# A graph layer's update phase: the order of its engines, and counts inverted once and spread by TensorE

### Which function is being tuned?

```python
xn = layernorm(x)
# graph network: mean over the edges that end in a node, then two dense layers
s   = segment_sum(relu([xn[row], edge] @ W1 + b1) @ W2 + b2, col)
cnt = segment_sum(1, col)
agg = s / maximum(cnt, 1.0)
h   = relu([xn, agg, u] @ W3 + b3) @ W4 + b4
gnn = layernorm(h + xn) * gamma + beta
# attention without softmax: features of q times sums over all nodes, divided by its norm
y   = A*einsum(qn, qn, kv_mod) + scale**2*einsum(qn, kv) + scale**4*vsum
mix = (y[..., 1:] / y[..., :1]) @ Wproj.T + bproj
x   = x + gnn + mix
# experts: the two best of 16 by a gate, on layernorm(x)
x   = x + ffn(layernorm(x))
```

### What does the change do?

VectorE inverts the counts of all tiles once, before the first one, on 25 partitions: a DMA lays the counts of tile t in partition t of `counts`. For each tile TensorE multiplies a column of the identity, broadcast over 128 columns, with `counts`, which puts tile t's inverse counts on all 128 partitions of a part of PSUM that `mean` reads. Besides, all three engines take the work of a tile in another order.

```diff
+                sp.wait_ge(s["counts_made"], 1)
+                sp.dma_start(counts[0:NT - 1, :], c["acc"][0:1, FB, 0:(NT - 1) * P].rearrange("a (t n) -> a t n", n=P)).then_inc(counts_in, 16)
+                sp.dma_start(counts[NT - 1:NT, 0:LAST], c["acc"][0:1, FB, (NT - 1) * P:N]).then_inc(counts_in, 16)
...
 # TensorE, aggregate(t), behind its products into ps_agg
-                    last.then_inc(s["agg_done"], 1)
+                    pe.wait_ge(s["inverse_made"], 1)
+                    nc.tensor.matmul(ps_inv[:, 0:r], c["ident"][0:NT, t:t + 1].to_broadcast([NT, P]), counts[:, 0:r], start=True, stop=True).then_inc(s["agg_done"], 1)
...
 # TensorE, attend(g, between): between the tail products and the head products
+                    between()
...
 # TensorE, the loop over tiles
                     first_layer(t, 0)
-                    start_inner(t)
+                    first_layer(t, 1)
                     if f is not None:
                         turn_o(f)
-                    first_layer(t, 1)
-                    if f is not None:
-                        project(f)
+                    start_inner(t)
                     if e is not None:
                         count(e)
+
+                    def between():
+                        if f is not None:
+                            project(f)
...
 # ScalarE, the loop over tiles
                     relu(t, 0)
+                    if t == 0:
+                        relu(0, 1)
+                        spread(0, 0)
+                        spread(0, 1)
+                    spread(t + 1, 0)
                     if f is not None:
                         copy_oT(f)
-                    relu(t, 1)
-                    if t == 0:
-                        spread(0, 0)
-                        spread(0, 1)
+                    if t:
+                        relu(t, 1)
+                    spread(t + 1, 1)
                     if f is not None:
                         root2(f)
                         scale_z(f)
-                    spread(t + 1, 0)
-                    spread(t + 1, 1)
...
 # VectorE
-                def invert(t):
+                def invert():
+
+                    dve.wait_ge(counts_in, 32)
+                    nc.vector.tensor_scalar(counts[:, :], counts[:, :], 1.0, None, ALU.max).then_inc(s["setup_step"], 1)
+                    dve.wait_ge(s["setup_step"], 4)
+                    nc.vector.reciprocal(counts[:, :], counts[:, :]).then_inc(s["inverse_made"], 1)
...
-                    link(nc.vector.tensor_scalar(cnt[:, 0:r], c["acc"][:, FB, t * P:t * P + r], 1.0, None, ALU.max))
-                    link(nc.vector.reciprocal(cnt[:, 0:r], cnt[:, 0:r]))
...
-                    nc.vector.tensor_tensor(aggT[t % 2][:, 0:r], aggT[t % 2][:, 0:r], cnt[:, 0:r], ALU.mult).then_inc(s["agg_ready"], 1)
+                    nc.vector.tensor_tensor(aggT[t % 2][:, 0:r], aggT[t % 2][:, 0:r], ps_inv[:, 0:r], ALU.mult).then_inc(s["agg_ready"], 1)
...
 # VectorE, the loop over tiles
-                    end_inner(t)
-                    if t + 1 < NT:
-                        inverse = invert(t + 1)
                     if t == 0:
-                        mean(1, inverse)
+                        end_inner(0)
+                        mean(1)
                         head(0, 0)
                         head(0, 1)
+                    head(t + 1, 0)
+                    if t:
+                        end_inner(t)
                     if f is not None:
                         start_z(f)
                     if e is not None:
                         fill(e)
                     if f is not None:
                         centre_z(f)
-                    head(t + 1, 0)
-                    if 1 <= t and t + 1 < NT:
-                        mean(t + 1, inverse)
                     head(t + 1, 1)
                     if t == NU:
                         end_inner(t + 1)
+                    if 1 <= t and t + 1 < NT:
+                        mean(t + 1)
```

More of the change, by code:

```diff
@@ L1054, in update_phase @@
         oT = [l.sb(f"oT{p}", [P, 2, P]) for p in range(2)]
-        cnt = l.sb("cnt", [P, P])
+        counts = l.sb("counts", [NT, P])
         aggT = [l.sb(f"aggT{p}", [P, P]) for p in range(2)]
@@ L1087, in update_phase @@
         ps_agg = ps_g[:, 0:P]
+        ps_inv = ps_g[:, 2 * P:3 * P]
         s = {k: l.sem(k) for k in (
@@ L1092, in update_phase @@
             "z_ready", "xr_ready", "z_turned", "zT_ready", "gate_done", "gate_read", "routed", "fill_made", "counted", "filled", "row_ready",
-            "row_step", "agg_step", "o_step", "first_step", "route_step", "bias_done")}
+            "row_step", "agg_step", "o_step", "first_step", "route_step", "bias_done", "counts_made", "inverse_made")}
+        counts_in = l.sem("counts_in")
         loaded = [l.sem(f"loaded{p}") for p in range(2)]
@@ L1264, in aggregate @@
                     for k in range(FB):
-                        last = nc.tensor.matmul(ps_agg[:, 0:r], w2[:, k, :], c["acc"][:, k, t * P:t * P + r], start=(k == 0), stop=(k == FB - 1))
-                    last.then_inc(s["agg_done"], 1)
+                        nc.tensor.matmul(ps_agg[:, 0:r], w2[:, k, :], c["acc"][:, k, t * P:t * P + r], start=(k == 0), stop=(k == FB - 1))
+                    pe.wait_ge(s["inverse_made"], 1)
+                    nc.tensor.matmul(ps_inv[:, 0:r], c["ident"][0:NT, t:t + 1].to_broadcast([NT, P]), counts[:, 0:r], start=True, stop=True).then_inc(s["agg_done"], 1)
                 def start_inner(g):
@@ L1275, in start_inner, with attend @@
                     nc.tensor.matmul(ps_i[:, 0:w], c["gram"][:, g % 2, :], plain[p][:, 0:w], start=True, stop=True, skip_group_check=True).then_inc(s["inner_done"], 1)
-                def attend(g):
+                def attend(g, between):
                     p, w = g % 2, width_of(g)
@@ L1282, in attend @@
                         pe.wait_ge(s["o_done"], g - 1)
+                    pe.wait_ge(tail_in[p], loads_of(g, 2 * PER, 2 * PER))
                     for k in range(2):
@@ L1384, in _ @@
                         second_layer(0)
-                        attend(0)
+                        attend(0, between)
                     else:
-                        attend(t)
+                        attend(t, between)
                         if t == NU:
                             start_inner(NU + 1)
-                            attend(NU + 1)
+                            attend(NU + 1, lambda: None)
                         if t + 1 < NT:
@@ L1511, in _, with mean @@
             def _(dve):
-                def invert(t):
-                    r = rows_of(t)
-                    link = Chain(dve, s["agg_step"], t, 3)
-                    link(nc.vector.tensor_scalar(cnt[:, 0:r], c["acc"][:, FB, t * P:t * P + r], 1.0, None, ALU.max))
-                    link(nc.vector.reciprocal(cnt[:, 0:r], cnt[:, 0:r]))
[L1517 to L1521, removed]
+                def invert():
[3 more added lines that the diff above has]
+                    nc.vector.reciprocal(counts[:, :], counts[:, :]).then_inc(s["inverse_made"], 1)
+                def mean(t):
+                    r = rows_of(t)
+                    link = Chain(dve, s["agg_step"], t, 1)
+                    degree = c["acc"][:, FB, t * P:t * P + r]
                     dve.wait_ge(s["agg_done"], t + 1)
-                    link(nc.vector.scalar_tensor_tensor(aggT[t % 2][:, 0:r], counts, b2[:, 0:1], ps_agg[:, 0:r], ALU.mult, ALU.add))
-                    nc.vector.tensor_tensor(aggT[t % 2][:, 0:r], aggT[t % 2][:, 0:r], cnt[:, 0:r], ALU.mult).then_inc(s["agg_ready"], 1)
+                    link(nc.vector.scalar_tensor_tensor(aggT[t % 2][:, 0:r], degree, b2[:, 0:1], ps_agg[:, 0:r], ALU.mult, ALU.add))
+                    nc.vector.tensor_tensor(aggT[t % 2][:, 0:r], aggT[t % 2][:, 0:r], ps_inv[:, 0:r], ALU.mult).then_inc(s["agg_ready"], 1)
                     link.end()
@@ L1650, in place @@
                     link.end()
+                nc.vector.memset(counts[:, :], 1.0).then_inc(s["counts_made"], 1)
                 link = Chain(dve, s["setup_step"], 0, 1)
@@ L1667, in _ @@
                 dve.wait_ge(s["consts_ready"], 2)
-                mean(0, invert(0))
+                invert()
+                mean(0)
                 for t in range(NT):
```

### What did one profiled run look like?

The page is one execution under the profiler, slowest core; times in us unless marked ns, Lnnn a source line. Parts: engine busy times, 40 slices in busy tenths (PEclk is TensorE's granted clock), DMA queues, the critical chain, the costliest instruction groups (busy, mean ns, idle before and its releaser), DMA issues. The chain is left out here.

```text
span 1689.9 us, 28785 instructions
## 1 busy us (share of the span) xinstructions
PE 1482.1 (88%) x8270; PEld 899.8 (53%) x8271; DVE 1051.9 (62%) x2148; ACT 694.2 (41%) x1471; POOL 672.1 (40%) x698
## 2 busy tenths in 40 slices
PE   5999997799999999999798998998993199999686
PEld 3344442233333333333377777777772199999632
DVE  4777785366666666666468777778774534444266
ACT  1555554244444444444254454544541023323232
POOL 3333342777777777777200001001012312222275
PEclk9999997899999999999799999999996599999855
DMA  3223331988888788888586576666621487222254
GB/s 84 88 88 99 95 91 53 341 266 265 265 265 264 255 256 266 263 263 257 141 196 172 154 170 166 159 165 164 159 76 48 162 262 247 68 71 69 59 149 144
DMA packets 164107, 288.34 MB, mean 171 GB/s; under 512 B 34608, under 2 KB 109605, under 8 KB 164022
## 3 DMA queue, kind: packets, MB, share of 16 engines
q1 hardware_dynamic: 112166, 146.79, 31.2%
q0 software_dynamic: 42640, 132.14, 24.5%
q10 hardware_dynamic: 9216, 8.39, 1.6%
HBM read 241.52 MB, written 45.69 MB: 170 GB/s over the span
## 5 line engine op out<-in xcount | busy, mean ns | idle before, releaser
L842 POOL DMA_INDIRECT e_hid<-proj_kept,n_src x416 | 396.8, 954 | 142.0 <-issue 134.4
L857 PE MATMUL e_ps_h<-n_w1b,e_attr 128*128 128x512 f32 x832 | 393.4, 613 | 25.7 <-DVE e_hid L939 14.6
L939 DVE TENSOR_TENSOR e_hid<-e_ps_h,e_hid 128x1024 f32<-128x1024 f32 x207 | 252.1, 1223 | 155.4 <-PE e_ps_h L857 97.4
L971 ACT ACTIVATE e_hid<-e_hid 128x1024 f32<-128x1024 f32 x207 | 218.7, 1057 | 296.2 <-DVE e_hid L939 294.4
L857 PEld LDWEIGHTS e_ps_h<-n_w1b,e_attr 128*128 128x128 f32 x832 | 149.4, 191 | 271.8 <-issue 175.5
L1733 POOL DMA_INDIRECT rows_kept<-u_z,u_row x50 | 50.0, 1000 | 422.2 <-DVE u_row L1649 401.1
L2001 ACT ACTIVATE m_hT<-m_ps_h,w_b 128x128 f32<-128x128 f32 x256 | 73.1, 368 | 200.0 <-PE m_ps_h L1962 199.9
L1534 DVE TENSOR_TENSOR u_head_b<-u_head_a,u_head_b 128x2048 f32<-128x2048 f32 (+1 forms) x52 | 112.0, 2158 | 65.4 <-ACT u_head_b L1429 65.2
L2048 POOL DMA_DIRECT2D outs_kept<-m_y x64 | 49.6, 775 | 205.9 <-DVE m_y L2015 205.9
L1243 PE MATMUL u_ps_h<-u_xT,v_w 128*128 128x128 f32 (+1 forms) x800 | 130.5, 288 | 0.9 <-DVE u_aggT L1524 0.9
L1962 PEld LDWEIGHTS m_ps_h<-m_zT,m_w_tile 128*128 128x128 f32 x1024 | 127.5, 196 | 5.0 <-DVE m_zT L2029 1.8
(11 more groups left out here) (300 smaller groups left out, 2084.8 us busy)
## 6 DMA issues: line engine op xcount, KB each, us to landing
e_attr<-in_attrT SPq DMA_DIRECT2D x34, 768.0 KB, 6.7
u_head_b<-qT_kept SPq DMA_DIRECT2D x96, 256.0 KB, 4.4
w_w<-in_ew SPq DMA_DIRECT2D x32, 512.0 KB, 5.6
u_head_a<-qT_kept SPq DMA_DIRECT2D x96, 128.0 KB, 3.1
m_z<-rows_kept ACTq DMA_DIRECT2D x64, 128.0 KB, 2.1
outs_kept<-m_y POOLq DMA_DIRECT2D x64, 128.0 KB, 2.2
e_hid<-proj_kept,n_src POOLq DMA_INDIRECT x416, 4.5
proj_kept<-a_proj SPq DMA_DIRECT2D x24, 256.0 KB, 2.0
```

Source lines behind the costliest of these rows:

```text
L842: nc.gpsimd.indirect_dma_start(out=hid[slot][0:r, lane, :], out_offset=None, in_=d["proj"][:, :], in_offset=bass.IndirectOffsetOnAxis(ap=c ...
L857: last = nc.tensor.matmul(ps_h[j][0:r, lane % 2, :], attr[p][:, at:at + r], w1b[:, :], start=True, stop=True)
L939: last = nc.vector.tensor_tensor(hid[slot][:, 2 * j:2 * j + 2, :], ps_h[j][:, :, :], hid[slot][:, 2 * j:2 * j + 2, :], ALU.add)
L971: last = nc.scalar.activation(hid[slot][:, 2 * j:2 * j + 2, :], hid[slot][:, 2 * j:2 * j + 2, :], ACT.Relu)
```

### How fast was the old version?

| | |
|---|---|
| time, median of 3 runs | 1690.68 us (1690.2 to 1691.33) |
| the profiled execution's own time | 1691.59 us |
| its span in the trace | 1689.9 us |
| mean granted TensorE clock | 0.93 |
| busy over the whole span: TensorE matmul, VectorE, ScalarE, GpSimd | 88%, 62%, 41%, 40% |

### What was expected?

A ring of waiting engines bounds the old loop; after the change TensorE does, 15.54 + 0.3 = 15.8 us, plus 0.4 us of waits: 16.2 us. Saving 1.2 us on some 23 tiles, 28 us, less 3, nets 25: 1665 us, 1653 to 1683.

### Did it help?

Change in run time: -1.3%.

The kernel got faster: 1668.95 us (1667.87 to 1674.16) against 1691.01 us, a ratio of 0.9874 with a 95% interval of 0.9852 to 0.9896. In the profiled execution the span fell from 1689.9 to 1666.2 us.

What follows compares the result with a forecast made beforehand.

Steps and rivals of the forecast that it cites:

- That no engine bounds the old loop, but a ring: Update phase, 17.40 us per tile: TensorE computes 15.54 us, VectorE 13.65 us; engines waiting for each other set the time.
- What cuts the ring: Inner product and turn of o behind the whole first layer, spreads ahead of the norm: 16.2 us per tile, 1.2 us saved.
- the price of the counts' product: TensorE's added two-pass product per tile, put at 0.3 us, from 0.29 us for one aggregation pass taken alone.
- 15.54 us of TensorE's work: TensorE's computing per tile in the update loop, taken as unchanged; with 0.3 us added it bounds the loop at 15.8 us.
- 0.4 us of waits: Left per tile on TensorE, mainly before aggregation, which needs counts VectorE reaches only behind a 2.29 us head product.
- The reciprocals: VectorE loses clip and reciprocal, 0.22 + 0.95 us per tile, and then needs about 12.5 us.
- About 3 us for the counts by DMA: Cost of bringing the counts in before the first tile, about 3 us, set against 28 us saved.
- The clock: TensorE's windows at clock 0.90 may become rarer with its gap gone, giving some us more; no size given.
- The way to slower: First spread finds its loads late, TensorE stalls before aggregation by over 1.6 us; at 2 us near 1704 us; slower 0.07.

### Why was the prediction right, and where its sum was off?

The prediction named 1665 us, within 1653 to 1683; 1668.95 us was measured. In what follows a step is the time from one tile's aggregation to the next one's in the steady part of the update phase, and a ring is a circle of engines that wait for each other by turns. The main cause of the gain is that ScalarE spreads the next tile's features right behind the first relu, and VectorE takes the head product ahead of the norm: these two orders alone, with TensorE's order as it was and the reciprocals kept per tile on VectorE, brought the step from 17.40 to 16.02 us and the time to 1656.71 us, 0.9799 of the kernel before. Inverting the counts once and spreading them by TensorE gave part of it back: with it the step is 16.63 us.

- **That no engine bounds the old loop, but a ring: division, TensorE's turn and projection, layer norm, ScalarE's spread, head products, division.** Right, but the ring had a second branch. With clip and reciprocal off VectorE and the old orders kept, VectorE had 1.17 us less to do per tile and the step fell by 0.06 us; what was freed became a wait for the projection. The prediction did not see that VectorE's own queue, from the division to the norm, took almost as long as the way over TensorE: VectorE stood only 0.17 us before the projection.
- **What cuts the ring.** The prediction gave the credit to both halves, TensorE's order (inner product and turn of o behind the whole first layer) and the spreads ahead of the norm. Only the second was needed. TensorE's order alone left a step of 17.26 us, since VectorE's queue took its time up to the norm all the same and ScalarE still came to the spread only behind the norm; and with the other two orders in place it added nothing to the step: 16.02 us with it and without it, 0.9798 and 0.9799 of the time of the kernel before. The Trainium skill's page "TensorE: Matmul & The Clock Gate", in its section "Architectural detail: the array is 16× 32×32, not 1× 128×128", says that ScalarE and VectorE take their queues strictly first in, first out. The traces agree: with the spread behind the norm in the code (TensorE's order alone changed) it began 0.03 us after the norm's last instruction on ScalarE (1003.49 to 1003.52 us), and moved up in the code it began 0.02 us after the relu (1010.26 to 1010.28 us).
- **The step that failed: the price of the counts' product.** The sum set 0.3 us for its two passes, about the 0.29 us that the trace before shows for a single pass of the aggregation. It lengthened the step by 0.61 us, the difference between 16.63 us with it and 16.02 us with the reciprocals left on VectorE, and TensorE's work per step grew by the same 0.61 us, from 15.54 to 16.15 us, in the new orders as in the old. The other terms of the step held: 15.54 us of TensorE's work and 0.4 us of waits were named, and 15.54 and 0.48 us were measured without the product. So the step was 16.63 us instead of 16.2, which over 20 steps is 8.6 us less of gain than forecast. In the trace the product's first weight load starts 0.19 us later than the second layer's does without it, and 0.42 us pass from there to the second layer's; why is not shown.
- **The reciprocals.** That VectorE's freed time would not shorten the step was implied, but not drawn to its end: the 1.17 us of clip and reciprocal fit into a wait that VectorE has anyhow, so moving them to TensorE was a loss in the new order. The kernel with the new orders and the reciprocals kept ran in 1653.95 us, 0.9798 of the kernel before, against 0.9874 for the whole change. About 3 us for the counts by DMA ahead of the first tile were forecast, a term that no row of the trace before shows. No run shows it by itself either: the stretch from the phase's first clearing of `k_chosen` to the first division took 29.0 us in the changed kernel, 28.0 us in the kernel before, 25.6 us with the new orders and the reciprocals kept, and 33.3 us with the counts' way and the old orders.
- **The clock.** The prediction said only that the windows at clock 0.90 might become rarer. They went, and the four long steps of the kernel before (19.0 to 19.3 us instead of 17.40) were worth 6.8 us. With TensorE's gap of 1.9 us filled by products that nobody reads, and nothing else changed, they went too, and the time fell by 3 to 8 us at an unchanged step. This unpriced gain of 6.8 us and the 8.6 us of the underpriced product nearly cancelled: that the total came out closer than its terms is luck.
- **The way to slower** (a late spread that stalls the aggregation by more than 1.6 us) did not happen: the aggregation waited 0.48 us.

### What carries over to other kernels?

When engines wait for each other by turns, look for the queue position that holds up the ring: an instruction whose data are ready, standing behind one that waits for another engine. Moving it cost nothing here. Before work is taken off an engine, ask whether it stands in a wait of that engine; if so, it may be free where it is, as the 1.17 us of clip and reciprocal were in the new order, and on the engine that closes the ring even two short passes can be paid in full at each step, here 0.61 us.

### What did the runs show of the hardware?

With one gap of 1.9 us in each step of 17.40 us, every fifth step had a stretch of 3.3 us at a granted clock of 0.52 and took 1.63 us longer. With the gap at 1.2 us (the counts' product standing in the step), at 0.52 us (filled with products), or broken into several waits of at most 0.6 us (TensorE's new order alone), no such step was left; the longest exceptions were 0.3 us. Each of these runs also cut TensorE's idle time in the step as a whole, so whether the one long gap or the sum counts is not shown. Either way, idle time of TensorE that seems to cost nothing, since another engine sets the step, cost 6.8 us here.
